# Softmax buffers and weight-conversion buffers trade places in an attention and mixture-of-experts layer

## The diff under test

Attention gives up its four softmax buffers for one fp32 and one bf16 buffer, and the order of its work goes from four slices per phase to slice by slice, with the transposes of a slice behind the scores of the next. The conversion has jobs of twice the size, half as many, and four buffers in place of two.

```diff
-    smax_s = [SM(16 + i) for i in range(4)]
...
-    _PSZ = [1664, 1792, 1920, 2048]
-    P_sb_s = [V(D0 + 147456, F32, 1664), V(O_S1, F32, 1792),
-              V(O_STW, F32, 1920), V(O_STW2, F32, 2048)]
-    P_bf_s = [V(201408, BF16, 1664), V(O_STXB, BF16, 1792),
-              V(O_STX + 4096, BF16, 1920), V(O_STX, BF16, 2048)]
+    P_bf = V(O_PBF, BF16, 2048)
+    P_sb = V(O_PSB, F32, 2048)
...
-    cv_buf = [V(197312, BF16, 1024), V(199360, BF16, 1024)]
+    cv_buf = [V(O_STW, BF16, 2048), V(O_STW + 4096, BF16, 2048),
+              V(O_S1, BF16, 2048), V(O_S1 + 4096, BF16, 2048)]
...
-            for fh_ in range(4):
+            for fh_ in range(2):
                 cv_jobs.append((w1_h[e_, dc_ * 128:(dc_ + 1) * 128,
-                                     fh_ * 1024:(fh_ + 1) * 1024],
+                                     fh_ * 2048:(fh_ + 1) * 2048],
...
-        for rc_ in range(FF // 128):
-            cv_jobs.append((w2_h[e_, rc_ * 128:(rc_ + 1) * 128, :],
-                            w2b_h[e_, rc_ * 128:(rc_ + 1) * 128, :]))
+        for rc_ in range(FF // 256):
+            cv_jobs.append((
+                w2_h[e_, rc_ * 256:(rc_ + 1) * 256, :]
+                .rearrange("(a p) d -> p a d", p=128),
+                w2b_h[e_, rc_ * 256:(rc_ + 1) * 256, :]
+                .rearrange("(a p) d -> p a d", p=128)))
...
-        n = src.shape[-1]
-        sl = i % 2
-        w = [(cCVO[sl], cv_out_at[i - 2])] if i >= 2 else []
+        n = int(np.prod(src.shape[1:]))
+        sl = i % 4
+        w = [(cCVO[sl], cv_out_at[i - 4])] if i >= 4 else []
         sc.add("gpsimd", (lambda s2, sl2, n2: lambda g: g.dma_start(
             cv_buf[sl2][:, 0:n2], s2))(src, sl, n), waits=w,
             incs=[(cCVI[sl], 16)])
...
     for g, h in ghs:
-        for s_ in range(4):
-            emit_scores(g, h, s_)
-        for s_ in range(4):
-            emit_max(g, h, s_)
+        emit_scores(g, h, 0)
         if prev_av is not None and K_AV:
             emit_av(*prev_av)
-        for s_ in range(4):
-            emit_exp(g, h, s_)
-        for s_ in range(4):
-            emit_norm(g, h, s_)
+        emit_tail(g, h, 0)
+        for s_ in range(1, 4):
+            emit_scores(g, h, s_)
+            if K_TR:
+                emit_transposes(g, h, s_ - 1)
+            emit_tail(g, h, s_)
         if K_TR:
-            for s_ in range(4):
-                emit_transposes(g, h, s_)
+            emit_transposes(g, h, 3)
```

More of the change, by code:

```diff
@@ L93, in build_nc @@
     ctx = ExitStack()
-    AR_BYTES = 204736
+    AR_BYTES = 204288
     ar = ctx.enter_context(nc.sbuf_tensor("arena", [128, AR_BYTES], mybir.dt.uint8))
@@ L138, in build_nc @@
     lrstd, lnmb, epsb, lm2, llog = SM(8), SM(9), SM(10), SM(11), SM(12)
-    smax_s = [SM(16 + i) for i in range(4)]
-    ssum_s = [SM(20 + i) for i in range(4)]
-    srr_s = [SM(24 + i) for i in range(4)]
     xstage = V(O_STX, F32, 2, 1024)
@@ L522, in emit_scores @@
         sfull = (4 * g + s_) * 128
-        psb = P_sb_s[s_]
-        sc.add("vector", (lambda sf, pb2: lambda v: v.tensor_add(
-            pb2[0:128, sf:sf + 128], ps_sc[:, sf:sf + 128], madd[:, :]))(sfull, psb),
+        sc.add("vector", (lambda sf: lambda v: v.tensor_add(
+            P_sb[0:128, sf:sf + 128], ps_sc[:, sf:sf + 128], madd[:, :]))(sfull),
             waits=[(cPE, scores_at[(g, h, s_)])], incs=[(cVE, 1)])
@@ L529, in emit_scores @@
         if sfull > 0:
[L530 to L538, removed]
-        evF_at[(g, h, s_)] = cSA.n
[L541 to L545, removed]
+            sc.add("scalar", (lambda sf: lambda s: s.copy(
+                P_sb[0:128, 0:sf], ps_sc[:, 0:sf]))(sfull),
+                waits=[(cPE, scores_at[(g, h, s_)]),
+                       (cVE, evD_at[(g, h, s_)])], incs=[(cSA, 1)])
+        evF_at[(g, h, s_)] = cSA.n
+        sc.add("vector", (lambda tu: lambda v: v.reduce_max(
+            smax[:, :], P_sb[0:128, 0:tu], AX.X, negate=True))(t_used),
             waits=[(cSA, evF_at[(g, h, s_)]), (cVE, evD_at[(g, h, s_)])],
@@ L548, in emit_max, with emit_tail @@
         mx_at[(g, h, s_)] = cVE.n
-    def emit_exp(g, h, s_):
+    def emit_tail(g, h, s_):
         t_used = (4 * g + s_ + 1) * 128
-        fh = g * 16 + h
+        pk = prev_key(g, h, s_)
         w = [(cVE, mx_at[(g, h, s_)])]
[L554 to L561, removed]
+        if pk is not None:
+            w.append((cPE, trpk_at[pk]))
+        sc.add("scalar", (lambda tu: lambda s: s.activation(
+            P_bf[0:128, 0:tu], P_sb[0:128, 0:tu], AF.Exp,
+            bias=smax[:, 0:1], scale=1.0, accum_out=ssum[:, :]))(t_used),
             waits=w, incs=[(cSA, 1)])
         exp_at[(g, h, s_)] = cSA.n
[L565 to L572, removed]
+        sc.add("vector", lambda v: v.reciprocal(srr[:, :], ssum[:, :]),
+               waits=[(cSA, exp_at[(g, h, s_)])], incs=[(cVE, 1)])
+        sc.add("vector", (lambda tu: lambda v: v.tensor_scalar_mul(
+            P_bf[0:128, 0:tu], P_bf[0:128, 0:tu], srr[:, 0:1]))(t_used),
             incs=[(cVE, 1)])
@@ L578, in emit_transposes @@
         slot = s_
-        pb = P_bf_s[s_]
         packs = [(tb0, min(4, sc_abs + 1 - tb0)) for tb0 in range(0, sc_abs + 1, 4)]
@@ L588, in emit_transposes, with mk_tr @@
                 w.append(pu)
-            def mk_tr(tb0_, cnt_, ps_, pb2):
+            def mk_tr(tb0_, cnt_, ps_):
                 def f(t):
@@ L595, in f @@
                             ps_[:, j * 128:(j + 1) * 128],
-                            pb2[0:128, (tb0_ + j) * 128:(tb0_ + j + 1) * 128],
+                            P_bf[0:128, (tb0_ + j) * 128:(tb0_ + j + 1) * 128],
                             identb[:, :])
@@ L599, in mk_tr, with mk_evs, f @@
                 return f
-            sc.add("tensor", mk_tr(tb0, cnt, ps, pb), waits=w, incs=[(cPE, 1)])
+            sc.add("tensor", mk_tr(tb0, cnt, ps), waits=w, incs=[(cPE, 1)])
             last_pe = cPE.n
[L604 to L611, removed]
-            if pi % 2 == 0:
-                sc.add("scalar", mk_ev(tb0, cnt, ps, slot),
+            if pi % 2 == 0:
+                def mk_evs(tb0_, cnt_, ps_, sl_):
+                    def f(s):
+                        return s.copy(
+                            PTg[:, tb0_:tb0_ + cnt_, sl_ * 128:(sl_ + 1) * 128],
+                            ps_[:, 0:cnt_ * 128].rearrange("p (a b) -> p a b",
+                                                           a=cnt_))
+                    return f
+                sc.add("scalar", mk_evs(tb0, cnt, ps, slot),
                        waits=[(cPE, last_pe)], incs=[(cSA, 1)])
@@ L618, in emit_transposes, with mk_evv, f @@
             else:
-                sc.add("vector", mk_ev(tb0, cnt, ps, slot),
+                def mk_evv(tb0_, cnt_, ps_, sl_):
+                    def f(v):
+                        return v.tensor_copy(
+                            PTg[:, tb0_:tb0_ + cnt_, sl_ * 128:(sl_ + 1) * 128],
+                            ps_[:, 0:cnt_ * 128].rearrange("p (a b) -> p a b",
+                                                           a=cnt_))
+                    return f
+                sc.add("vector", mk_evv(tb0, cnt, ps, slot),
                        waits=[(cPE, last_pe)], incs=[(cVE, 1)])
@@ L658, in build_nc @@
         for dc_ in range(NDC):
-            for fh_ in range(4):
+            for fh_ in range(2):
                 cv_jobs.append((w1_h[e_, dc_ * 128:(dc_ + 1) * 128,
-                                     fh_ * 1024:(fh_ + 1) * 1024],
+                                     fh_ * 2048:(fh_ + 1) * 2048],
                                 w1b_h[e_, dc_ * 128:(dc_ + 1) * 128,
-                                      fh_ * 1024:(fh_ + 1) * 1024]))
-        for rc_ in range(FF // 128):
-            cv_jobs.append((w2_h[e_, rc_ * 128:(rc_ + 1) * 128, :],
-                            w2b_h[e_, rc_ * 128:(rc_ + 1) * 128, :]))
+                                      fh_ * 2048:(fh_ + 1) * 2048]))
+        for rc_ in range(FF // 256):
[4 more added lines that the diff above has]
+                .rearrange("(a p) d -> p a d", p=128)))
     cv_out_at = {}
```

## The program it belongs to

```python
q, k, v = (einsum('bsd,hda->bhsa', x, W) + b for W, b in ...)
scores = einsum('bhsa,bhta->bhst', q, k) / sqrt(64)
pattern = softmax(where(causal, scores, -100000.0))
z = einsum('bhst,bhta->bsha', pattern, v)
x = layernorm(x + einsum('bsha,had->bsd', z, Wo) + bo)
probs = softmax(x @ w_router); sel = argmax(probs); wgt = max(probs)
for e in range(8):
    y = relu(x @ w1[e] + b1[e]) @ w2[e] + b2[e]
    out = out + where(sel == e, wgt, 0) * y
x = layernorm(x + out)
```

## The kernel as it stood

| | us |
|---|---|
| median of 2 runs | 8729.03 (8717.96 to 8740.1) |
| the profiled execution: its own time | 8652.9 |
| the profiled execution: span of its slowest core | 8651.4 |
| spans of the 8 cores | 8592.5 to 8651.4 |
| TensorE (PE) busy | 5085.1 (59%) |
| ScalarE (ACT) busy | 1683.0 (19%) |
| VectorE (DVE) busy | 1077.4 (12%) |
| GpSimd (POOL) busy | 279.5 (3%) |

### Profiler output for the unedited kernel

How to read it: one execution, slowest core, us unless ns; L and a number is a source line. 1 busy time by engine, 2 the same in 40 slices (tenths; PEclk the granted TensorE clock), 3 DMA queues, 4 the chain that set the end, 5 groups by cost and what they waited for, 6 DMA issues and landing times. The chain is left out here.

```text
span 8651.4 us, 72694 instructions; the slowest of 8 cores (8592.5 to 8651.4 us)
## 1 busy us (share of the span) xinstructions
PE 5085.1 (59%) x21370; PEld 1928.4 (22%) x21370; DVE 1077.4 (12%) x1873; ACT 1683.0 (19%) x2518; POOL 279.5 (3%) x552
## 2 busy tenths in 40 slices
PE   3534444444400067777767777775777775777776
PEld 1211111111100022222222222222222222222222
DVE  0133333333300030000010000001000001000001
ACT  2134444444300021111111111111111111111111
POOL 0011111111111000000000000000000000000000
PEclk9855555555555589999989999998999998999999
DMA  2155555555555533333323333323333332333332
GB/s 69 29 93 107 107 104 109 108 102 105 111 101 103 113 92 104 101 105 106 102 79 101 109 101 102 108 83 96 101 104 107 102 99 81 108 101 102 109 101 77
DMA packets 620667, 852.24 MB, mean 99 GB/s; under 512 B 88568, under 2 KB 350984, under 8 KB 620304
## 3 DMA queue, kind: packets, MB, share of 16 engines
q1 hardware_dynamic: 399024, 444.82, 15.9%
q0 software_dynamic: 73824, 134.27, 12.5%
q10 hardware_dynamic: 147456, 268.50, 11.1%
HBM read 839.07 MB, written 142.61 MB: 113 GB/s over the span
## 5 line engine op out<-in xcount | busy, mean ns | idle before, releaser
L1047 PE MATMUL ps_all<-arena 128*128 128x512 bf16 x8192 | 1946.7, 380 | 877.6 <-DMA arena<-w2b 797.2
L1011 PE MATMUL ps_all<-arena 128*128 128x512 bf16 x8192 | 1947.8, 380 | 452.2 <-PE ps_all L1011 372.3
L1024 ACT ACTIVATE arena<-ps_all,arena 128x512 bf16<-128x512 f32 x1024 | 703.5, 687 | 4109.8 <-DMA arena<-w2b 2643.1
L1047 PEld LDWEIGHTS ps_all<-arena 128*128 128x128 bf16 x8192 | 730.1, 97 | 2093.3 <-issue 1370.6
L1011 PEld LDWEIGHTS ps_all<-arena 128*128 128x128 bf16 x8192 | 730.7, 97 | 1671.4 <-issue 949.9
L1064 DVE SCALAR_TENSOR_TENSOR arena<-ps_all,arena 128x1024 f32<-128x1024 f32 x128 | 164.3, 1284 | 5077.6 <-PE ps_all L1047 5060.3
L594 PE MATMUL ps_ta<-arena 128*128 128x128 bf16 x1344 | 198.8, 292 | 529.2 <-ACT arena L606 207.9
L785 PE MATMUL ps_o<-arena 128*128 128x512 bf16 x256 | 66.9, 408 | 698.8 <-DVE arena L723 680.8
L511 PE MATMUL ps_sc<-arena 64*128 64x512 bf16 (+3 forms) x640 | 271.8, 546 | 348.4 <-ACT arena L536 314.7
L674 POOL DMA_DIRECT2D arena<-w x512 | 272.4, 532 | 2278.8 <-DMA arena<-w 2248.9
L543 DVE TENSOR_REDUCE arena<-arena 128x1 f32<-128x128 f32 (+15 forms) x256 | 329.3, 1286 | 61.7 <-DVE arena L543 42.1
(11 more groups left out here) (99 smaller groups left out, 1178.1 us busy)
## 6 DMA issues: line engine op xcount, KB each, us to landing
arena<-w1b SPq DMA_DIRECT2D x256, 1024.0 KB, 5.4
arena<-w2b ACTq DMA_DIRECT2D x1024, 256.0 KB, 2.7
arena<-w POOLq DMA_DIRECT2D x512, 256.0 KB, 4.2
w1b<-arena SPq DMA_DIRECT2D x256, 256.0 KB, 2.9
w2b<-arena SPq DMA_DIRECT2D x256, 256.0 KB, 2.0
arena<-x SPq DMA_DIRECT2D x32, 512.0 KB, 3.5
out<-arena SPq DMA_DIRECT2D x16, 512.0 KB, 2.7
arena<-wq SPq DMA_DIRECT2D x8, 512.0 KB, 4.4
```

What stands on the lines that cost most here:

```text
L1011: ii = t.matmul(ps_all[:, b2_ * 512:(b2_ + 1) * 512], W1R[:, g2 % 4, dc, (f2 % 4) * 128:(f2 % 4 + 1) * 128], XT1[:, dc, :], start=(dc == 0 ...
L1024: return s.activation(HT[:, f2, :], ps_all[:, b2_ * 512:(b2_ + 1) * 512], AF.Relu, bias=b1s[:, e2, f2:f2 + 1], scale=1.0)
L1047: ii = t.matmul(ps_all[:, q * 1024 + half * 512: q * 1024 + (half + 1) * 512], HT[:, f2, q * 128:(q + 1) * 128], rhs[:, half * 512:(half + ...
```

## On the chip

The edit saved 8.4% of the run time.

The changed kernel takes 7962.4 us, the median of 11 runs (7951.59 to 8078.53), against 8688.87 us for the kernel before (10 runs). The ratio is 0.9163, with a 95% interval of 0.914 to 0.9186: faster by 8.4%. The profiled execution has a span of 7953.0 us against 8651.4 us, 698.4 us less.

The account below looks back on a forecast made before the run. Weight conversion, one load in flight, was taken to set the start of everything after it: 256 x 7.3 = 1,870 us, ending 680 us earlier; 8729 - 680 = 8049, plus a little for attention, 8,070 us; 8 in 10 between 7,930 and 8,280.

Parts of the forecast that it names:

- The cost of a load: Conversion loads on the GpSimd queue: 4.99 us each, 2.1 transfer plus 2.9 issue and latency; a double load 7.1, allowed 7.3.
- the rival of 10 us or more: Conversion: a double load costs 10 us or more, ending at 3,010 us; time 8,740 us; no separate chance given.
- The allowance of 0.2 us for the short rows of w2: Conversion: a double load put at 7.3 us instead of 7.1, since w2 loads keep short rows and have twice as many.
- Four buffers add no second load in flight: Conversion: with four buffers, still only one load in flight; no time of its own.
- Attention: Stream beside conversion: slice-by-slice chain, 39 to 48 us per late head, ending about 2,150 to 2,500 us.
- take back a part of the gain: Attention, ending near the conversion, may take 0 to 180 us of the 680 us gain.
- The sum: Whole kernel: 8729 - 680 = 8049 us, and a little back if attention ends last: 8,070 us.

## Afterwards

### Why the prediction was right

**The main cause.** The expert weights were converted by 512 loads, each of which waited until the one before had landed: of the 4.99 us from load to load, packets filled about 2.1 us (an estimate from the queue's share of the span), and 2.9 us were issue and waiting. Half as many loads of twice the size pay that dead time half as often. The old job size put back into the changed kernel, with its four buffers and its new attention kept, gives 8610.08 us, nearly the time before (8653.9 us on the same chip). Double jobs alone, in the kernel before, give 7957.97 us, the time of the whole change (7962.4 us). With the small jobs kept but loads and stores no longer waiting for their predecessors, the loads go 2.86 us apart and the time is 7888.75 us (one execution, on another chip). So it is the series that costs, and the job size mainly dilutes it.

**The cost of a load: its sum was right, its split was not.** The prediction split the 4.99 us into 2.1 us of transfer and 2.9 us paid once per load, and put a double load at 2.9 + 4.2 = 7.1 us. It measured 7.09 us; the rival of 10 us or more did not come. But the same measure of the transfer, the queue's share of the span, gives 11.3% x 7953.0 / 256 = 3.5 us after the change, and leaves 3.6 us for the rest. Transfer took 0.7 us less than forecast and the rest 0.7 us more, and the two cancel: the mechanism held, the exact 7.1 us is in part luck. Of the 740 us by which the last load starts sooner, some 560 us come from the rest, paid half as often, and some 180 us from a shorter transfer of the same bytes (1081 us in all before, 899 us after), which the prediction had put at nothing. Why the transfer got shorter is not shown. Larger packets need not be the reason: the small jobs, once they wait for no predecessor, took 11.4% x 7887.1 = 899 us as well. The allowance of 0.2 us for the short rows of w2 was not needed, so the last load started near 2,260 us where the prediction had the loads end near 2,320 us. The Trainium skill, "DMA: Bandwidth & Descriptors", section "Anatomy of one DMA — SWDGE (gpsimd) path", gives a load from this queue about 2.0 us that do not depend on its size, and names waiting for the write's confirmation as most of it. The traces agree on the order of the fixed part: landing in 4.2 and 6.3 us leaves 4.2 - 2.1 = 2.1 us that the second half of the data does not pay again. In the stretches of one kind alone it is 4.6 - 1.8 = 2.8 us for the w1 loads and 3.9 - 2.4 = 1.5 us for the w2 loads. What this time consists of, no run here shows.

**Four buffers add no second load in flight: right.** With four buffers and small jobs the loads stayed 4.97 us apart; with two buffers and double jobs they were 7.10 us apart, against 7.09 us with four.

**Attention: right.** The prediction allowed 39 to 48 us for a late head in the new order and an end between 2,150 and 2,500 us. A head measured 44.19 us, where 44.35 us was before, and attention ended at 2324.6 us, both near the middle. Over the whole stage the new order ended 32 us sooner (2324.6 us against 2356.2 us). The chain from slice to slice costs no more than the phase order did, so losing the four softmax buffers cost nothing. But attention became the stream that ends last, some 57 us behind the conversion: the last store was issued at 2265.1 us and needed about 3 us to land. The prediction had foreseen that attention might take back a part of the gain, and this is the part.

**The sum: 659 us forecast, 727 us measured between the medians.** Between the two profiled executions the projection started 679.5 us earlier, close to the 659 us. Two misses offset each other there: conversion gained 740 us and not 680, and attention took back 61 us of it and not 21. Behind the projection the profiled execution is another 19 us shorter. Of the 108 us between the predicted 8070 us and the measured 7962 us, 40 us are the base: two runs of the kernel before had a median of 8729 us, ten have 8689 us. The other 68 us are the difference of 727 and 659: about 20 us before the projection starts, 19 us behind it, and 28 us because the profiled execution of the kernel before (8652.9 us) lies further below its median than that of the kernel after (7954.64 us).

**What stays open.** From the first projection matmul to the end, the same code took 5,615 us before, 5,596 us after, and 5,541 to 5,577 us in the kernels of the four experiments. In those profiles the matmuls of the second expert product sat idle for the w2 loads for 797, 778 and 717 to 759 us. In five of the six kernels the stretch is shorter where this wait is shorter, by about as much; the changed kernel with the old jobs is the exception, with the shortest wait (717 us) and 5,577 us. Why the wait differs was not tried, and one of the six ran on another chip than the rest of the experiments. The scatter is as large as the effect of the new attention, so that effect is read from the start of the projection and not from the span.

### What to carry to other kernels

When a queue's idle time ends with the landing of its own previous transfer, divide the cycle into transfer and the rest before choosing a remedy: the rest is paid per transfer, so larger transfers dilute it and a second one in flight hides it. Measure both parts again afterwards, since both can move, as they did here. More buffers did nothing here while the issue order still waited for the last landing, and freeing one side of the copy only moved the series to the other. Then look for the stream next in line: the gain ends where that one does, here 57 us after the conversion.

### What the runs showed of the hardware

- Transfers that overlapped landed later well before all engines were busy. Freeing the loads raised a store's median landing from 2.4 to 3.8 us, at 53.9 + 19.1 = 73% of the 16 engines' time between 800 and 2400 us; freeing both raised it to 4.4 us and a small load's from 4.1 to 6.3 us, at 88%. The throughput still rose from 106 to 183 GB/s.
- Attention hardly noticed. With the new order it ended between 2316.8 and 2324.6 us, whether the core's DMA engines moved about 106, 129, 149 or 183 GB/s beside it.
- The mean granted clock of TensorE rose from 0.835 to 0.862, but no work became faster by it: its busy time is 5085.1 us before and 5080.6 us after. Between 2400 and 2900 us of the kernel before the engine had nothing to do and the granted clock was 0.50, the lower of its two levels (1.2 GHz); that stretch has gone.
